# Layer 0's expert routing moved into the rotary attention before it, and its output sums into the latent attention after it

## The diff under test

Routing is cut into five groups of sequences. In each step of the rotary attention the sequence finished three steps before is transposed and its logits are made, into free columns of the O banks. When a group's logits are there, VectorE does its gating in three parts over several steps, TensorE counts the ranks (a running count is carried from group to group), ScalarE scales the rows and GpSimd scatters them. That is possible before all tokens are counted because each expert now has its own region of 4096 rows in DRAM; the scratch tensor grows from 23 blocks of 256 rows to 129, and all 129 are zeroed at the start in three DMAs. Sequences 0 to 9 are scattered inside the attention; the last sequence's logits, the last group of three sequences and the scatters of sequences 10 to 15 are left to the expert phase. A small table then says from which block each of the 23 tiles is loaded; the loads have four buffers in place of two. After the tiles, four sequences are gathered and two are summed up; the other gathers, sums and norms are in the steps of the latent attention.

```diff
+            if self.upstream and has(k + 7):
+                self.upstream.gather(pool, k + 7)
...
+            if self.routed:
+                for q in self.routed.SCATTERS.get(k, ()):
+                    if q == 0:
+                        self.rows_zeroed(pool)
+                    self.routed.scatter(pool, q)
+            if self.upstream and has(k + 5):
+                self.upstream.norm_scale(pool, k + 5)
...
+            self.routed.logits(pe, k - 3)
+            if k in self.routed.RANKS:
+                self.routed.ranks(pe, self.routed.RANKS[k])
...
                 values(new)
+            if self.routed and has(k - 3):
+                self.routed.row_transposes(pe, k - 3, e["x"], e["ot"], k)
...
                 latent_rows(later)
+            if self.routed and has(k - 3):
+                side(k)
...
+                if self.routed and has(k - 3):
+                    self.routed.side_read(pe, k)
                 weighted(k, 0)
...
+            if self.routed and k in self.routed.EXPS:
+                self.routed.exps(act, self.routed.EXPS[k])
...
+            if self.routed and has(k - 3):
+                self.routed.row_copy(act, k - 3)
...
+            if self.routed and has(k - 3):
+                self.routed.side_copies(act, k)
...
+            if self.routed:
+                for q in self.routed.SCATTERS.get(k, ()):
+                    self.routed.scaled(act, q)
+            if self.upstream and has(k + 4):
+                self.upstream.normed(act, k + 4)
...
+                if k in self.routed.SLOTTED:
+                    self.routed.slots(dve, self.routed.SLOTTED[k])
...
                 row_max(k + 1, 4)
+                if self.routed:
+                    for g, part in self.routed.GATE.get(k, ()):
+                        self.routed.gate_part(dve, g, part)
+            if self.upstream and has(k + 5):
+                self.upstream.sums(dve, k + 5)
...
+    GROUPS = ((0, 4), (4, 7), (7, 10), (10, 13), (13, 16))
+    GATE = {7: ((0, 0),), 8: ((0, 1),), 9: ((0, 2),), 10: ((1, 0),), 11: ((1, 1),), 12: ((1, 2),), 13: ((2, 0),), 14: ((2, 1),),
+            15: ((2, 2),), 16: ((3, 0), (3, 1), (3, 2))}
+    EXPS = {8: 0, 11: 1, 14: 2, 16: 3}
+    RANKS = {10: 0, 13: 1, 15: 2, 17: 3}
+    SLOTTED = {11: 0, 14: 1, 16: 2}
+    SCATTERS = {11: (0, 1), 12: (2, 3), 14: (4, 5), 15: (6,), 16: (7, 8), 17: (9,)}
...
-        self.rows = nc.dram_tensor(f"{name}_rows", [self.NT * self.SLOTS, P], F32, kind="Internal").ap()
-        self.made = nc.dram_tensor(f"{name}_made", [self.NT * self.SLOTS, P], F32, kind="Internal").ap()
-        self.LOGITS, self.WEIGHT, self.CHOSEN, self.SLOT, self.TILES = 3, 26, 24, 41, 44
+        self.rows = nc.dram_tensor(f"{name}_rows", [self.PAD + 1, self.SLOTS, P], F32, kind="Internal").ap()
+        self.made = nc.dram_tensor(f"{name}_made", [self.NT, self.SLOTS, P], F32, kind="Internal").ap()
...
+    def ranks(self, pe, g):
+        c, s, w = self.c, self.s, self.w
+        n, out = self.places(g)
+        if g == 0:
+            before = w["base"][:]
+        else:
+            m, _ = self.places(g - 1)
+            before = w["RK"][:, (g - 1) % 2, m, :]
+            pe.wait_ge(s["rank"], g)
+        pe.wait_ge(s["chosen"], g + 1)
+        pe.matmul(out, c.ident[:], before.unsqueeze(1).broadcast_to((P, n + 1, NE)), start=True, stop=False, skip_group_check=True)
+        pe.matmul(out[:, 0:n, :], w["earlier"][:], w["ohb"][:, 0:n, :], start=False, stop=False, skip_group_check=True)
+        for j in range(n):
+            mm = pe.matmul(out[:, j + 1:n + 1, :], w["ones_b"][:], w["ohb"][:, j:j + 1, :].broadcast_to((P, n - j, NE)),
+                           start=False, stop=j == n - 1, skip_group_check=True)
+        mm.then_inc(s["rank_ps"], 1)
...
+    def scaled(self, act, q):
+        c, s, w = self.c, self.s, self.w
+        act.wait_ge(s["weight"], self.group_of(q) + 1)
+        if q >= 2:
+            act.wait_ge(s[f"scat{q % 2}"], 16 * T * (q // 2))
+        for t in range(T):
+            n = 2 * q + t
+            act.activation(w["z"][:, q % 2, t, :], c.X[:, q, t, :], ACT.Copy, scale=w["wt"][:, n:n + 1]).then_inc(s["z"], 1)
+
+
+    def scatter(self, pool, q):
+        s, w = self.s, self.w
+        pool.wait_ge(s["slot"], self.group_of(q) + 1)
+        for t in range(T):
+            pool.wait_ge(s["z"], 2 * q + t + 1)
+            pool.indirect_dma_start(self.rows.rearrange("a r d -> (a r) d"), bass.IndirectOffsetOnAxis(w["sli"][:, 2 * q + t:2 * q + t + 1], 0),
+                                    w["z"][:, q % 2, t, :], None).then_inc(s[f"scat{q % 2}"], 16)
...
+        if part == 0:
+            dve.wait_ge(s["lg"], self.GROUPS[g][1])
+            link(dve.tensor_tensor(LG, w["LGR"][:, cols, :], by_expert(w["bg"][:]), ALU.add))
+            link(dve.tensor_reduce(mx, LG, AX.X, ALU.max, negate=True))
+            dve.tensor_tensor(LG, LG, by_token(mx), ALU.add).then_inc(s["shifted"], 1)
...
+    def gather(self, pool, q):
+        s, w, e = self.s, self.w, self.e
+        if q >= 4:
+            pool.wait_ge(e["res"].sem, e["res"].at(q - 4))
+        for t in range(T):
+            pool.indirect_dma_start(w["yt"][:, q % 4, t, :], None, self.made.rearrange("a r d -> (a r) d"),
+                                    bass.IndirectOffsetOnAxis(w["from"][:, 2 * q + t:2 * q + t + 1], 0))\
+                .then_inc(s[f"got{q % 4}"], 16)
...
+        for q in range(self.GROUPS[3][0], B):
+            self.scatter(pool, q)
+        pool.wait_ge(s["table"], 2)
...
+        self.stored(pool)
+        pool.wait_ge(s["from"], 1)
         for q in range(4):
-            gather(q)
-        for g in range(4):
-            for q in range(4 * g + 4, min(4 * g + 8, B)):
-                gather(q)
-            scales(g)
+            self.gather(pool, q)
+        for q in range(2):
+            self.norm_scale(pool, q)
...
-            if j >= 2:
-                sp.wait_ge(s["tx_ps"], j - 1)
-            sp.dma_start(self.c.xin[:, j % 2], self.rows[j * self.SLOTS:(j + 1) * self.SLOTS].rearrange("(t p) d -> p t d", t=T))\
-              .then_inc(s[f"in{j % 2}"], 16)
+            if j >= 4:
+                sp.wait_ge(s["tx_ps"], j - 3)
+            a = sp.value_load(w["at"][0:1, j:j + 1], min_val=0, max_val=self.PAD)
+            sp.dma_start(w["row"][:, j % 4], self.rows[bass.ds(a, 1)].rearrange("o (t p) d -> p (o t) d", t=T)).then_inc(s[f"in{j % 4}"], 16)
...
-        sp.wait_ge(s["scat"], 16 * B * T)
+            sp.dma_start(self.made[j].rearrange("(t p) d -> p t d", t=T), w["yg"][j % 2]).then_inc(s[f"out{j % 2}"], 16)
+
+        sp.wait_ge(s["table"], 2)
+        for par in range(2):
+            sp.wait_ge(s[f"scat{par}"], 16 * B * T // 2)
+        for j in range(4):
+            load(j)
         for j in range(self.NT):
-            load(j)
-            if j >= 2:
-                store(j - 2)
-        store(self.NT - 2)
-        store(self.NT - 1)
-
-    def pe(self, pe):
+            store(j)
+            if j + 4 < self.NT:
+                load(j + 4)
...
+        last = len(self.GROUPS) - 1
+        self.row_transposes(pe, B - 1, x, ot, B)
+        self.side_read(pe, B + 1)
+        self.logits(pe, B - 1)
+        pe.wait_ge(s["lg"], B)
+        self.ranks(pe, last)
...
+        self.slots(dve, g - 1)
+        for part in range(3):
+            self.gate_part(dve, g, part)
+        self.slots(dve, g)
+        self.table(dve)
...
+        for q in range(2):
+            self.sums(dve, q)
...
-            sp.dma_start(rows.rearrange("(n p) d -> p n d", p=P),
-                         routed["zeros"][:].unsqueeze(1).broadcast_to((P, rows.shape[0] // P, P))).then_inc(zeroed, 16)
+            for k in range(ZEROS):
+                sp.dma_start(rows[43 * k:43 * k + 43].rearrange("a (n p) d -> p (a n) d", p=P),
+                             routed["zeros"][:].unsqueeze(1).broadcast_to((P, 43 * T, P))).then_inc(zeroed, 16)
```

More of the change, by code:

```diff
@@ L479, in output, with side @@
             mm.then_inc(e["out_ps"].sem, 1)
+        def side(k):
+            if has(k + 2):
+                pe.wait_ge(e["v"].sem, e["v"].at(k + 2))
+            else:
+                pe.wait_ge(e["res"].sem, e["res"].at(k - 2))
+            self.routed.logits(pe, k - 3)
+            if k in self.routed.RANKS:
+                self.routed.ranks(pe, self.routed.RANKS[k])
         def step(k):
@@ L496, in step @@
             if has(k - 2):
+                if self.routed and not has(k):
+                    self.routed.side_read(pe, k - 1)
                 output(k - 2)
@@ L711, in step @@
                 row_max(k + 1, 1)
+            if self.routed:
+                if k in self.routed.SLOTTED:
+                    self.routed.slots(dve, self.routed.SLOTTED[k])
+                if not has(k + 1):
+                    for g, part in self.routed.GATE.get(k, ()):
+                        self.routed.gate_part(dve, g, part)
             if has(new):
@@ L2450, in __init__ @@
         self.NA = self.NJ // 2
```

(188 more changed lines are left out.)

234 lines of the change are left out of this document (75 added, 159 removed).

## The program it belongs to

```python
# x: (16, 256, 128); _layernorm has no parameters
x = _layernorm(x + _L0_attn_ref(x, ...))     # 16 heads of 8, rotary, causal
x = _layernorm(x + _L0_ffn_ref(x, ...))      # below
x = _layernorm(x + _L1_attn_ref(x, ...))     # latent attention, 16 heads of 8, rotary, causal
...
def _L0_ffn_ref(x, gate_w, gate_b, w1, b1, w2, b2):   # E = 8, H = 512, K = 2
    logits = jnp.einsum('bsd,de->bse', x, gate_w) + gate_b
    scores = jax.nn.softmax(logits, axis=-1)
    topk_s, topk_i = jax.lax.top_k(scores, K)
    onehot = jax.nn.one_hot(topk_i, n_exp, dtype=scores.dtype)
    dispatch = jnp.einsum('bske,bsk->bse', onehot, topk_s)
    xf = x.reshape(-1, Dx)
    wf = dispatch.reshape(-1, n_exp)
    out = jnp.zeros_like(xf)
    for i in range(n_exp):
        wi = wf[:, i:i + 1]
        h = jax.nn.relu(xf * wi @ w1[i] + b1[i])
        y = h @ w2[i] + b2[i]
        out = jnp.where(wi > 0, y, out)
    return out.reshape(Bx, Sx, Dx)
```

## The kernel as it stood

| what | value |
|---|---|
| time, median of 3 | 1667.35 us |
| the profiled execution's own time | 1670.65 us |
| its span in the profile | 1668.9 us |
| PE busy | 1355.3 us, 81% |
| DVE busy | 969.5 us, 58% |
| ACT busy | 772.2 us, 46% |
| POOL busy | 293.7 us, 18% |

### One profiled run, no edit

One profiled execution on the slowest core, in us unless ns is written; L12 is line 12 of the kernel. 1 busy time (PEld: TensorE's weight loads), 2 busy tenths in 40 slices (PEclk: granted clock), 3 DMA queues, 4 the chain that ended last, 5 costly groups with the idle time before them and its releaser, 6 DMA issues.

```text
span 1668.9 us, 33911 instructions
## 1 busy us (share of the span) xinstructions
PE 1355.3 (81%) x12547; PEld 1062.3 (64%) x12547; DVE 969.5 (58%) x2699; ACT 772.2 (46%) x1435; POOL 293.7 (18%) x553
## 2 busy tenths in 40 slices
PE   5999999971376506999999965799996999998987
PEld 3666666650366505676676644566665999997667
DVE  4577777614244333677777658344444666665856
ACT  1455565521122123556666544467674555553332
POOL 0000010004422370011111024011110111011433
PEclk7899999965788856999999979699998999998989
DMA  9200000000111110000000000000000000000001
GB/s 313 69 2 2 2 2 2 1 1 30 46 42 45 47 39 1 2 2 1 2 2 1 2 1 1 1 2 2 2 1 1 2 2 2 2 2 1 1 17 35
DMA packets 32786, 30.35 MB, mean 18 GB/s; under 512 B 4768, under 2 KB 29424, under 8 KB 31984
## 3 DMA queue, kind: packets, MB, share of 16 engines
q1 hardware_dynamic: 30576, 24.00, 4.6%
q0 software_dynamic: 2048, 4.20, 0.8%
HBM read 17.96 MB, written 10.22 MB: 17 GB/s over the span
## 4 chain that ended last, share of the span: by engine, by line
PE 64%; DVE 12%; issue 8%; POOL 6%; ACT 6%; DMA 4%; SPq 1%; POOLq 0%; DVEq 0%; ACTq 0%
PE O L2185 7%; PE S L378 6%; PE A L331 4%; PE S L368 4%; PE S L365 3%; DMA xin<-moe_rows 3%; PE O L2602 3%; DVE nm L627 3%; PE O L441 3%; PE S L924 2%; ACT probs L568 2%; PE S L2167 2%; PE O L994 2%; PE O L425 2%; PE S L2169 2%
## 5 line engine op out<-in xcount | busy, mean ns | idle before, releaser
L568 ACT ACTIVATE probs<-S 128x1024 f32<-128x1024 f32 x192 | 196.7, 1025 | 203.4 <-PE S L378 202.7
L627 DVE TENSOR_REDUCE nm<-S 128x4 f32<-128x1024 f32 x128 | 156.5, 1222 | 73.5 <-PE S L378 73.5
L2253 ACT ACTIVATE probs<-S,eb 128x256 f32<-128x256 f32 x256 | 107.7, 473 | 117.5 <-PE S L2169 117.5
L2185 PE MATMUL O<-ew,probs 128*128 128x128 f32 x1024 | 137.8, 277 | 0.3 <-ACT probs L2253 0.2
L170 POOL TENSOR_TENSOR ve<-mv,eps 128x2 f32<-128x2 f32 x112 | 22.1, 197 | 623.7 <-DVE mv L162 623.7
L2185 PEld LDWEIGHTS O<-ew,probs 128*128 128x128 f32 x1024 | 124.9, 191 | 5.2 <-ACT probs L2253 3.5
L630 DVE TENSOR_REDUCE nm<-S 128x8 f32<-128x1024 f32 x64 | 78.4, 1225 | 62.5 <-PE S L378 61.8
L378 PE MATMUL S<-KS,QS 32*128 32x128 f32 (+1 forms) x1024 | 110.1, 314 | 0.0
L378 PEld LDWEIGHTS S<-KS,QS 32*128 32x128 f32 x1024 | 73.8, 190 | 56.7 <-issue 56.7
L378 PE MATMUL S<-QS,KS 32*128 32x256 f32 (+1 forms) x1024 | 106.7, 306 | 0.0
L181 DVE TENSOR_SCALAR X<-res,mv,rstd 128x128 f32<-128x128 f32 x224 | 82.4, 409 | 40.1 <-POOL rstd L174 39.3
(11 more groups left out here) (375 smaller groups left out, 3524.8 us busy)
## 6 DMA issues: line engine op xcount, KB each, us to landing
ew<-in_w SPq DMA_DIRECT2D x2, 2048.0 KB
moe_rows<-zeros SPq DMA_DIRECT2D x1, 2944.0 KB, 13.2
xin<-moe_rows SPq DMA_DIRECT2D x23, 128.0 KB, 2.4
ew<-in_w SPq DMA_DIRECT2D x2, 1024.0 KB
out<-X SPq DMA_DIRECT2D x16, 128.0 KB, 1.8
moe_made<-ctx_sb SPq DMA_DIRECT2D x12, 128.0 KB, 1.8
moe_made<-ctxT SPq DMA_DIRECT2D x11, 128.0 KB, 1.8
probs<-in_spread SPq DMA_DIRECT2D x1, 1024.0 KB, 5.2
```

The source lines that it names most:

```text
L568: act.activation(c.probs[:, n].rearrange("p b g l -> p b (g l)"), c.S[:, 1], ACT.Exp, scale=self.scale).then_inc(e["probs"].sem, 1)
L627: dve.tensor_reduce(c.nm[:, 1, 2 * pr:2 * pr + 2, 2 * u:2 * u + 2], c.S[:, 0].rearrange("p b (g k) -> p b g k", g=2), AX.X, ALU.max, negat ...
L2185: mm = pe.matmul(c.O[:, x % 2, t * P:(t + 1) * P], w["h"][:, x % 2, j, t * P:(t + 1) * P], w["w2"][:, x * NJ + j], start=j == 0, stop=j == ...
L2253: act.activation(w["h"][:, x % 2, j], c.S[:, x % 2, bank, col:col + L], ACT.Relu, bias=w["b1"][:, x * self.NJ + j:x * self.NJ + j + 1]).th ...
```

## A guess before measuring

The prediction took the kernel around the change to be bound by chains, not by an engine. It summed 56 + 36 + 42 - 22 - 11 = 101 us saved, giving 1566 us, between 1540 and 1596.

## Timing with the edit

The kernel now needs 8.2% less time.

The changed kernel takes 1533.09 us (median of 4 runs, 1531.01 to 1533.22) against 1666.84 us before (median of 4, 1664.58 to 1668.78): a ratio of 0.918, 95% interval 0.916 to 0.920. It is 133.8 us faster; the prediction said 101 and its range ended at 1540.

What follows compares the result with a forecast made beforehand.

Steps and rivals of the forecast that it cites:

- From the last norm to the first tile load 23 us are left of 79.: Ahead of the tiles: one sequence's logits, gating and six sequences' scatters remain, 23 us in place of 79, saving 56.
- The load's wait goes, but waits on VectorE and ScalarE take over part of it, so the tiles win 36 us.: Tile loop: of 72.6 us of waits on loads, 36 are won, as VectorE and ScalarE waits take over part.
- With four buffers that wait goes.: Tile loop: each load stands behind an earlier tile's store; four load buffers were to remove the 72.6 us wait.
- After the tiles 42 us are saved.: After the tiles: four sequences' gathers (10 us) and one norm (2) stand where 54 us stood, saving 42.
- TensorE has no slack in the rotary attention: 1.2 us a step for transposes and logits, 5 for the ranks, some for gating: 22 us.: Rotary attention: side work adds about 1.2 us in some 13 steps, ranks some 5, gating some more: 22 us lost.
- In the latent attention 0.7 us a step, 11 us.: Latent attention: sums, statistics and norms on VectorE and ScalarE add 0.7 us a step on the path, 11 us lost.
- Zeroing 129 blocks costs nothing.: Zeroing of 129 scratch blocks: runs behind the attention and costs nothing.

## Review

### Why the kernel is faster, and why by more than predicted

**The main cause.** The change takes 153 us out of the expert layer, a third of it by another order of DMAs in one queue and two thirds by moving chains of small steps into the attentions; it puts 18 us into the two attentions beside it. By the two profiles, the stretch from the last norm of the rotary attention to the first tile load fell from 80.3 to 21.1 us, the tile stretch from 140.9 to 88.8, and the stretch from the first gather to the start of the latent attention from 54.3 to 12.3. With only the store of each tile issued one tile later in the kernel before, it took 1614.7 us in place of 1666.1, and its tile stretch 88.0: the whole of the tile stretch's gain is the order. With all scatters left in the expert phase of the changed kernel it took 1555.5 us in place of 1533.1, and with all gathers and norms left there 1569.3. That the moved logits and gating save the other 33 us ahead of the tiles is read from the two profiles; no run put them back alone.

**"From the last norm to the first tile load 23 us are left of 79."** Right to 3 us: 59.1 us were saved, 56 predicted. (The 354.25 us from which it counted is the first gate product; the first transposes began at 353.05.) One sequence's logits, a gating chain over 48 columns at 0.2 us an instruction, and six sequences' scatters at 2.53 us each remain. With all sixteen sequences' scatters there, this stretch took 25.9 us more.

**"The load's wait goes, but waits on VectorE and ScalarE take over part of it, so the tiles win 36 us."** This is the step that failed most. The loop was named rightly, a load behind the store of an earlier tile; one turn of it in the kernel before is the sum of a tile's outputs, the store, the next load, and TensorE's transposes once it has landed:

```profile
500.33 0.42 DVE L2783 TENSOR_TENSOR ctxT<-O,b2c 128x256 f32<-128x256 f32 x1 [0.19 <-PE O L2602]
...
500.78 0.36 SPq L2528 DMA_DIRECT2D moe_made<-ctxT  x1
...
501.18 0.47 SPq L2523 DMA_DIRECT2D xin<-moe_rows  x1
...
503.56 0.44 PE L2574 MATMUL A<-ident,xin 128*128 128x128 f32 x2 [1.84 <-DMA xin<-moe_rows]
```

But what bounds a tile once the loop opens was guessed at half of the 72.6 us of waits. The trace of before had the terms: 12 hidden products at 0.12 us, two transposes for 0.44, 16 output products for 1.8, 3.7 us in all at the full clock. Now that TensorE does not wait ahead of them, the two transposes take 0.22 and a tile 3.44:

```profile
398.36 0.22 PE A L2844 x2
```

VectorE's and ScalarE's work for the tiles (62.7 and 37.1 us over 23 tiles, now) fits beside that. So nothing took over, the tiles became TensorE's alone at 3.44 us each, and 52.1 us were won. The clock is part of the gain: where TensorE waited for each load, its granted clock averaged 0.89 in this stretch, and now it is 0.96; in seven of the 23 tiles of before, the output products took 2.7 to 3.4 us in place of 1.8.

**"With four buffers that wait goes."** Wrong as a reason. With four buffers and the old order of the queue the changed kernel took 1599.3 us, slower by 66, and with two buffers and each store one tile later the tiles of the kernel before took 88.0 us. That the wait went all the same is luck in the prediction: the change happened to bring another order of the stores along with its buffers. A wait at the head of SyncE's queue held up the load behind it with four buffers as with two. This fits the Trainium skill, "DMA: Bandwidth & Descriptors", section "Anatomy of one DMA — SWDGE (gpsimd) path": a semaphore wait happens on the issuing sequencer ahead of dispatch, and the DMA engines only consume their queues. The traces agree: in the lines above the store is issued 0.03 us after the end of the sum that it waited for, and the load starts 0.04 us after that issue (0.8 us after it in the changed kernel with the old order).

**"After the tiles 42 us are saved."** Right, to the microsecond in that stretch: 54.3 to 12.3.

**"TensorE has no slack in the rotary attention: 1.2 us a step for transposes and logits, 5 for the ranks, some for gating: 22 us."** The direction was right, the size twice too large: 6.9 us in the steps and 3.1 in a late norm. The price of 1.2 us came from the expert phase of before, where the clock was 0.50; inside the attention it is 1.00, and a step grew from 18.40 to 18.76 us, 0.36 for the transposes and logits. Doing these twice added another 0.53 a step, close to half of 1.2; the first copy cost less because TensorE's idle time fell by 0.15 us a step. The ranks were put at 5 us: the step with the first group's ranks took 19.24 us, 0.48 more than its neighbours, and no run changed them alone. The gating parts cost the steady steps nothing, because they lie where VectorE had waited 2.2 us in each step for the last scores; but that gap is full now. Doing 19 of a group's 25 instructions twice cost 4.6 us a group on average, their whole length. The 3.1 us were not foreseen: the norm of the last sequence stands behind scatters in GpSimd's queue, and without scatters there it comes that much sooner.

**"In the latent attention 0.7 us a step, 11 us."** Close: 0.47 a step, 8.4 us in all. With gathers, sums and norms taken out, steps fell from 19.6 to 19.15 us. By the chain of waits the cost is ScalarE's norm, 0.77 us ahead of the exponentials; that reading was not tried alone.

**"Zeroing 129 blocks costs nothing."** It moves 14 MB more (30.4 MB of DMA traffic before, 44.3 now) in the first 100 us or so. The stretch to the first residual sum took 91.2 to 95.7 us in the six profiles with it, and 90.3 and 95.3 in the two without. So nothing is seen of it; no run changed the zeroing alone.

The terms missed by 3, 16, 0, 12 and 3 us, all to the same side; with the 2.5 us at the start, which the change does not explain, that is the whole of the 36 us between the predicted 101 and the 137.5 of the two spans (the medians differ by 133.8).

### What to carry to other kernels

For a loop of load, compute and store on one in-order queue, write down what each store waits for and which load stands behind it, before counting buffers: one more tile of distance was worth 51 us here, two more buffers nothing. When a loop's longest wait is removed, take its new period from the busiest engine's own row at the clock of a busy stretch, not from a share of the wait. Side work in a busy phase is free only up to the gap that its engine has at that place of the step; measure that gap (2.2 us here, 2.6 with the side work in; a part of 2.9 us still cost nothing, a second one its whole length), fill it once, and look at what stands behind the added work in every queue, as with the late norm here.

### What the runs showed of the hardware that was not expected

In the tile stretch the granted clock was lower where TensorE waited for every tile, so that the waits cost more than their length: 0.96 in the changed kernel, 0.89 in the kernel before, and 0.84 with the old order of the queue and the address read ahead of each load. There a tile took 6.8 us, though a turn of its loop with the output products at 1.8 us took 5.9. Reading a tile's block from a table into a register costs the queue 0.8 us between two DMA issues, against 0.04 with a fixed address; with the new order it cost nothing, as the tile stretch took 88.8 us with it and 88.0 in the kernel before with late stores, which has none. An indirect DMA of 128 rows holds GpSimd for 0.95 us and 0.3 us lie between two of them, inside the attention as outside; with them in its steps the rotary attention kept its 18.76 us a step.
